# mLSTM scores over all 128 rows, from head-masked key copies in six rooms

**Profile.** One profiled execution on the slowest core, in us unless ns is written; L12 is line 12 of the kernel. 1 busy time (PEld: TensorE's weight loads), 2 busy tenths in 40 slices (PEclk: granted clock), 3 DMA queues, 4 the chain that ended last, 5 costly groups with the idle time before them and its releaser, 6 DMA issues.

```text
span 650.5 us, 13502 instructions
## 1 busy us (share of the span) xinstructions
PE 517.7 (80%) x4921; PEld 394.3 (61%) x4925; DVE 344.1 (53%) x1109; ACT 244.5 (38%) x522; POOL 196.4 (30%) x293
## 2 busy tenths in 40 slices
PE   3786999558884899688888999899958577799960
PEld 1455777445472899544756666666634476699960
DVE  3744388642750233274536666757673265566672
ACT  4746354353010665555523343334314123233310
POOL 5411022330045000651103333323227440407513
PEclk9997799758565999897999999999976587799985
DMA  8994000000002961110500111011102331134322
GB/s 288 267 323 133 1 2 1 2 1 1 0 26 75 99 74 35 50 29 2 196 2 2 11 26 17 3 18 18 18 9 41 102 73 33 46 110 128 100 73 78
DMA packets 117743, 40.87 MB, mean 63 GB/s; under 512 B 76880, under 2 KB 115152, under 8 KB 116944
## 3 DMA queue, kind: packets, MB, share of 16 engines
q1 hardware_dynamic: 114464, 33.52, 22.0%
q0 software_dynamic: 3072, 6.30, 3.4%
q10 hardware_dynamic: 144, 0.19, 0.1%
HBM read 23.68 MB, written 16.32 MB: 61 GB/s over the span
## 4 chain that ended last, share of the span: by engine, by line
PE 62%; DVE 15%; ACT 6%; issue 6%; POOL 6%; DMA 4%; SPq 0%; POOLq 0%; DVEq 0%; ACTq 0%
PE bank L1517 8%; PE bank L1533 4%; PE bank L1378 4%; PE bank L1161 3%; PE bank L1335 3%; PE bank L1283 3%; PE bank L1272 3%; PE bank L1440 3%; PE bank L1426 3%; PE bank L1320 3%; DVE first_max_of L1979 2%; PE bank L1361 2%; PE bank L1234 2%; POOL slot_rows L707 2%; PE bank L1177 2%
## 5 line engine op out<-in xcount | busy, mean ns | idle before, releaser
L973 ACT ACTIVATE score_room<-bank 128x1152 f32<-128x1152 f32 (+1 forms) x43 | 48.3, 1124 | 103.4 <-PE bank L1429 103.4
L740 POOL TENSOR_SCALAR_AFFINE_SELECT score_room<-score_room 128x256 f32<-128x256 f32 x128 | 48.0, 407 | 123.2 <-ACT score_room L973 123.1
L1517 PE MATMUL bank<-sel_room 128*128 128x128 f32 x424 | 62.2, 293 | 1.5 <-issue 1.5
L1517 PEld LDWEIGHTS bank<-sel_room 128*128 128x128 f32 x424 | 55.8, 205 | 3.9 <-issue 1.7
L1966 DVE TENSOR_REDUCE first_max_of<-bank 128x3 f32<-128x384 f32 (+1 forms) x43 | 23.9, 556 | 51.6 <-PE bank L1381 51.6
L762 POOL DMA_INDIRECT w_room<-part_outputs,f_rows x32 | 31.2, 975 | 41.4 <-DMA part_outputs<-sel_room 32.6
L754 POOL DMA_INDIRECT part_rows<-XN,f_rows x32 | 31.4, 983 | 40.5 <-DVE f_rows L1929 32.3
L1533 PE MATMUL bank<-ctxT,h_room 128*128 x212 | 36.3, 297 | 8.7 <-DVE h_room L2033 8.5
L1017 ACT ACTIVATE h_room<-bank 128x256 f32<-128x256 f32 x53 | 20.4, 384 | 56.6 <-PE bank L1517 56.5
L1979 DVE TENSOR_REDUCE first_max_of<-bank 128x3 f32<-128x768 f32 (+1 forms) x43 | 40.6, 944 | 0.0
L1533 PEld LDWEIGHTS bank<-ctxT,h_room 128*128 128x128 f32 x212 | 30.3, 206 | 10.7 <-issue 10.1
(11 more groups left out here) (303 smaller groups left out, 1193.6 us busy)
## 6 DMA issues: line engine op xcount, KB each, us to landing
w_room<-in_w SPq DMA_DIRECT2D x2, 2048.0 KB, 11.5
part_outputs<-sel_room SPq DMA_DIRECT2D x11, 256.0 KB, 2.3
scan_room<-in_w SPq DMA_DIRECT2D x1, 2048.0 KB, 8.7
part_rows<-OV SPq DMA_DIRECT2D x2, 960.0 KB, 9.4
w_room<-part_rows SPq DMA_DIRECT2D x6, 256.0 KB, 4.3
slot_rows<-OV SPq DMA_DIRECT2D x1, 1472.0 KB, 16.2
part_rows<-OV SPq DMA_DIRECT2D x1, 1472.0 KB, 7.5
score_room<-slot_rows SPq DMA_DIRECT2D x5, 256.0 KB, 4.3
```

What stands on the lines that cost most here:

```text
L740: last = pool.affine_select(cells, cells, [[0, 2], [1, P]], ALU.is_ge, 0.0, base=0, channel_multiplier=-1)
L973: act.activation(pT[:, v % RING, 0:n, :], banks(3, n)[:, :, 0:CUT], ACT.Exp, scale=-float(AD) ** -0.5).then_inc(e_p, 1)
L1517: last = pe.matmul(ps[n % 2][:, k * P:(k + 1) * P], w12_now[:, n % 2, k * P:(k + 1) * P], turned, start=True, stop=True)
```

**Old kernel.**

- median of 3 runs (lowest, highest): 652.21 us (650.21, 664.25)
- profiled execution, its own time: 652.19 us
- its span: 650.5 us
- mean granted TensorE clock: 0.864
- busy share of the span: PE, PEld, DVE, ACT, POOL: 80%, 61%, 53%, 38%, 30%
- chain of waits, share of the span: PE, DVE, ACT, POOL, DMA: 62%, 15%, 6%, 6%, 4%
- the stage's score matmuls, first and last start: 59.2 us, 117.4 us

**Task.**

```python
def _mlstm_head(q, k, v, ig, fg, eps=1e-06):          # one batch, one head: q, k, v are 256 x 32
    s, dh = q.shape
    log_f = jax.nn.log_sigmoid(fg)
    cs = jnp.concatenate([jnp.zeros((1, 1), log_f.dtype), jnp.cumsum(log_f, axis=0)], axis=0)
    log_d = jnp.where(jnp.tri(s, dtype=bool), (cs - cs.T)[1:, 1:] + ig.T, neg)
    m = jnp.max(log_d, axis=-1, keepdims=True)
    d = jnp.exp(log_d - m)
    c = q @ (k.T / jnp.sqrt(dh)) * d                   # the scores that the change touches
    n = jnp.maximum(jnp.sum(c, axis=-1, keepdims=True), jnp.exp(-m))
    return c / (n + eps) @ v
```

**Modification.** For every batch, GpSimd writes four copies of the batch's 128 x 256 keys, each multiplied by a column that is one in the rows of one head and zero in the others (a new constant of four columns). Both score matmuls of a round then take all 128 rows of the head's copy and all 128 rows of the normed x; the rows of the other heads add zeros. The copies go around six rooms, QM and the five of scan_room. Batch 0 is copied once the context is there, batches 1 and 2 after the scan layer's last output matmul, and each later one three batches ahead, in GpSimd's loop over batches before that batch's power. TensorE waits once per batch for the copies (b_keys), and GpSimd waits to reuse a room until the batch that had it has been scored.

```diff
-                        (..., ("prio", E), ("one_row", 1), ("half", 2)):
+                        (..., ("prio", E), ("one_row", 1), ("half", 2), ("head", NH)):
...
+        head_keys = [QM[:]] + [scan_room[:, i, :].rearrange("p (h s) -> p h s", h=NH) for i in range(5)]
...
+        KEYS_AHEAD = 3
...
 # gpsimd, after the last scale_and_offset of the layer's norm
+            def spread_keys(b):
+                if b >= len(head_keys):
+                    pool.wait_ge(b_sc, NH * (b - len(head_keys) + 1))
+                for h in range(NH):
+                    last = pool.tensor_scalar(head_keys[b % len(head_keys)][:, h, :], ctxT[:, b * S:(b + 1) * S], col("head")[:, h:h + 1],
+                                              None, ALU.mult)
+                last.then_inc(b_keys, 1)
+
+            pool.wait_ge(s_ctxT, 16)
+            spread_keys(0)
+            pool.wait_ge(a_out, C)
+            for b in range(1, KEYS_AHEAD):
+                spread_keys(b)
             pool.wait_ge(c_wsum, 1)
             pool.tensor_tensor(wn[:], wsum[:], power[:, 1:2].to_broadcast([P, E]), ALU.pow)
             for b in range(B):
+                if b + KEYS_AHEAD < B:
+                    spread_keys(b + KEYS_AHEAD)
                 if chunk_behind(b + 1) is not None:
                     rstd_of(chunk_behind(b + 1))
                 pool.wait_ge(pow_asked, b + 1)
...
 # tensor engine
             def b_scores(r):
                 b, h = divmod(r, NH)
-                row = slice(HD * h, HD * h + HD)
+                keys = head_keys[b % len(head_keys)][:, h, :]
                 i0 = b * S
+                if h == 0:
+                    pe.wait_ge(b_keys, b + 1)
...
-                pe.matmul(sk[:, 0:S], ctxT[row, i0:i0 + P], xt[row, i0:i0 + S], start=True, stop=True)
-                pe.matmul(sk[:, S:CUT], ctxT[row, i0 + P:i0 + S], xt[row, i0 + P:i0 + S], start=True, stop=True).then_inc(b_sc, 1)
+                pe.matmul(sk[:, 0:S], keys[:, 0:P], xt[:, i0:i0 + S], start=True, stop=True)
+                pe.matmul(sk[:, S:CUT], keys[:, P:S], xt[:, i0 + P:i0 + S], start=True, stop=True).then_inc(b_sc, 1)
...
+    put("head", (np.arange(P)[:, None] // HD == np.arange(NH)[None, :]).astype(np.float32))
```

More of the change, by code:

```diff
@@ L76, in _pack_columns @@
                         ("gq", 8), ("gk", 8), ("gv", 8), ("gbias", 1), ("thr", 1), ("rms", HD), ("bo", D),
-                        ("waffT", E), ("gateT", E), ("b2", D), ("prio", E), ("one_row", 1), ("half", 2)):
+                        ("waffT", E), ("gateT", E), ("b2", D), ("prio", E), ("one_row", 1), ("half", 2), ("head", NH)):
         COLS[name] = (at, width)
@@ L329, in build @@
         b_turned = sem("b_turned")
+        b_keys = sem("b_keys")
         b_sc = sem("b_sc")
```

**Predicted.** The prediction took TensorE to bound the mLSTM stage, losing at most 6.8 us to a low clock. It summed 652.2 - 5.5 (clock) + 0.5 (VectorE's gate chain) = 647.2 us, range 641.5 to 652.5, with 0.89 for within 2%.

**Outcome.** The changed kernel took 643.23 us (median of 4 runs, 641.18 to 643.54). The runs of the kernel before beside it were 650.21 to 664.25 us. That is 1.2% less, or 7.7 us of the profiled 652.19 us; later differences from a ratio are reckoned in the same way. Each kernel was traced in one execution. In the profiled executions the span fell from 650.5 to 641.8 us and the mean granted clock rose from 0.864 to 0.878.

The account below looks back on a forecast made before the run.

Parts of the forecast that it names:

- 5.5 us for the clock: mLSTM rounds: score matmuls over 128 rows keep or restore the full clock, returning about 5.5 of at most 6.8 us.
- Its rival: mLSTM stage: clock falls as before from TensorE's earlier work, copies slow VectorE some 3 us, ending at 655 us; no separate chance.
- that the masked copies neither shorten nor lengthen a round: mLSTM rounds: a 128-column matmul takes 292 ns over 32 rows, 287 over 128, so round length as such stays unchanged.
- The term that was set to zero: mLSTM rounds: effect of the masked copies on round length apart from the clock, taken as none.
- the sum's 647.2 us: Whole kernel: 652.2 us less 5.5 for the clock plus 0.5 for VectorE's gate chain.
- VectorE, ScalarE and GpSimd have room: mLSTM stage, four stretches shown: TensorE is busy all the time and bounds it, while these three engines have room.
- that the clock stays at 1.00 once value matmuls over 128 rows run beside the scores: mLSTM stage before the change: clock returns after the first value matmuls over 128 rows and is 1.00 from then on.
- the copies: GpSimd: 0.64 us per copy, 2.5 a batch; first three batches, 7.6 us, fit its 14.5 us wait, later ones beside its power.
- The 0.5 us put down for a delay of VectorE's gate chain: Just before the mLSTM stage: GpSimd's copies may slow VectorE's gate chain, at an estimated 0.5 us.

**Why the time fell, and where the prediction was right and wrong.**

**The main cause was foreseen: the clock.** The kernel got faster mainly because TensorE no longer fell to half clock in the first rounds of the mLSTM stage. Its granted clock went from 0.64, 0.50 and 0.89 in the three stretches from 59 to 80 us to 1.00 in each, and the first of GpSimd's powers, one for each batch, came 13.3 us after the stage's first round in place of 21.0 us. With the scores put back to 32 rows and all else of the change kept, the clock fell to 0.50 again, the first power came after 21.1 us, and the kernel took 652.77 us, a ratio of 1.0026 to the kernel before. With a filler, a matmul more in every round that nobody reads, the rounds over 128 rows were about as long as those over 32 (1.21 and 1.23 us); the clock stayed at 1.00 and the kernel took 645.74 us, 0.78% or 5.1 us below the kernel before, of 1.2% or 7.7 us for the change itself. The prediction had 5.5 us for the clock. Its rival, that the clock falls because of what TensorE did ahead of the rounds, did not come true: from 56 to 60 us TensorE was busy for 2.75 us in the changed kernel and for 2.78 us with the scores put back to 32 rows, and only with 32 rows did the clock fall in the rounds that followed.

TensorE was busy for all of the stretch in which it ran at 0.50, so idle time in it did not bring the clock down. The Trainium skill, in "TensorE: Matmul & The Clock Gate", Part 1, has the clock follow from how busy the engine has recently been. By the busy column of the profile this case does not agree, since it reads 7.00 of 7.00 us both at 0.50 and at 1.00. With all else of the change kept, the rows that the score matmuls use made the difference.

**Wrong: that the masked copies neither shorten nor lengthen a round.** The step compared the duration of one matmul of 128 columns, 292 ns over 32 rows and 287 ns over 128, and took a round to be the sum of such durations. The 292 ns mix both levels of the clock; at 1.00 it is 269 ns over 32 rows and 274 ns over 128 in the changed kernel, so for one matmul the comparison holds. But in the chain of waits, at a clock of 1.00, a round takes 1.23 us with 32 rows and 1.00 us with 128. The loss is at the change from 128 rows to 32, ahead of the scores (0.13 us), and at the one from 32 to 96, behind them (0.11 us). The timeline view (start us, us) of the kernel before has the weight load of the 256-column scores (L1161) start 0.15 us after the matmul ahead of it:

```profile
97.67 0.22 PE L1160 MATMUL bank<-neg_ji_b,ident_b 128*128 128x128 bf16 x1
97.82 0.29 PEld L1161 LDWEIGHTS bank<-XNT,ctxT 32*128 32x128 f32 x2
```

In the changed kernel the same load starts together with the matmul ahead of it:

```profile
62.87 0.22 PE L1182 MATMUL bank<-neg_ji_b,ident_b 128*128 128x128 bf16 x1
62.87 0.30 PEld L1183 LDWEIGHTS bank<-XNT,QM 128*128 128x128 f32 x2
```

So with 128 rows on both sides the load starts earlier than at the change from 128 to 32 rows. The changes between 96 and 128 rows, which every round has too, cost nothing that the chain shows: its steps of 128 columns there take 0.06 us in both kernels. The Trainium skill, in "TensorE: Matmul & The Clock Gate", Part 2, says that weight loads are pulled ahead of running matmuls under conditions, on row groups among others. The trace agrees that they are pulled ahead, as the load starts at 62.87 us beside a matmul that runs for 0.22 us from then on; the conditions themselves no run here shows.

The term that was set to zero measured about 2.6 us: 7.7 us for the change less 5.1 us with the rounds made as long as before. The two come from different comparisons, whose intervals overlap, so this split is an estimate. Another run points higher: with 128 rows in the last six batches alone, and the low clock of the first two as before, the kernel was 4.5 us faster (1.8 to 7.2 us). Whether that came from shorter rounds, or from a clock that other executions of the kernel before lose in the later batches, is open.

The changed kernel took 4.0 us less than the sum's 647.2 us, and this term is, by the estimate, the larger part of it. That the time still lay inside 641.5 to 652.5 us is owed to a wide range, and not to a complete sum.

**Why 32 shorter rounds gave about 2.6 us and not 32 x 0.23 = 7.4 us.** After the first power the stage's bound changed. The chain of waits by line, first of the kernel before from 70 to 100 us, then of the changed kernel from 58 to 112 us:

```profile
by line: PE bank L1161 35.7%; PE bank L1177 24.9%; PE bank L1162 13.2%; PE bank L1157 10.5%; PE bank L1186 7.8%; PE bank L1160 3.3%; PE bank L1159 3.3%; PE bank L1158 3.2%
by line: POOL hv L718 18.5%; DVE score_room L1725 11.4%; issue 8.7%; PE bank L1183 6.3%; DVE hh L1706 5.6%; DVE hh L1716 5.4%; DVE hq L1715 4.9%; DVE hq L1708 4.9%; DVE hv L1709 4.8%; PE bank L1184 2.9%; DVE hn L1704 2.8%; DVE hr L1705 2.8%
```

It was TensorE alone; now GpSimd's power and VectorE's normalisation set a batch's period. First to last power lie 45.5 us apart, and were 46.5 us apart. From 74 to 108 us TensorE waits for VectorE and ScalarE, which work on its results (us in total, times, longest); in the kernel before it did not, from 80 to 116 us:

```profile
PE bank L1179 <- DVE score_room L1725: 2.3, 4, 1.0
PEld bank L1179 <- ACT h_room L893: 2.1, 2, 1.2
PE bank L1179 <- ACT h_room L893: 0.8, 1, 0.8
```

So, by this reading, the shorter rounds are worth their 0.23 us only in the first two batches and at the end of the stage. The prediction's "VectorE, ScalarE and GpSimd have room" held at the old length of a round and not at the new one.

**Wrong: that the clock stays at 1.00 once value matmuls over 128 rows run beside the scores.** That was read from the one trace of before. With 128 rows in the first two batches alone it fell from 1.00 to 0.50 at about 90 us, in the middle of batches that had both, and was low until about 121 us; that kernel took 652.4 us. With the copies made and all scores over 32 rows it fell three times, at about 61, 78 and 109 us, the last two while TensorE was busy throughout (both stretches, the clock third from the end):

```profile
78.00:80.00 2.00, 2.00 (x10) 1.40 (x9) 1.83 (x7) 0.70 (x2) 0.00 (x0) 0.59 0.00 0
108.00:110.00 2.00, 2.00 (x12) 1.56 (x12) 1.93 (x5) 0.73 (x2) 2.00 (x2) 0.77 0.00 0
```

The size of the gain was not hurt by this, but the reading of the mechanism was: with scores over 32 rows this stage can lose the clock in its later batches too, so they need the full rows as the first ones do.

**Mis-sized, with no large effect seen: the copies.** They were put at 0.64 us each and took 0.98 us. The 12 ahead of the stage still fit, as GpSimd's wait there went from 14.5 to 3.9 us. With no copies at all, and so no masking, the loop of eight batches was 1.2 us shorter, and the whole kernel took 640.6 us, in an interval that overlaps that of the change, so a cost beyond 1.2 us is neither shown nor excluded. The 0.5 us put down for a delay of VectorE's gate chain, just before the stage, can't be told from the spread: the first round began between 57.9 and 60.4 us in the traces, with copies and without.

**Given back behind the stage.** The first matmul behind it came 9.2 us earlier (at 115.2 in place of 124.4 us), the end of the span 8.7 us. From that matmul to the next stage's first (the expert bias's) the kernel before took 21.6 us and the changed one 22.9 us, at nearly the same clock (0.53 and 0.52), with VectorE busy 10.3 and 11.5 us. There VectorE still has the end of the mLSTM to do: the last power began 2.0 us after that matmul before, and 3.3 us after it now. That this overlap is what takes the 1.3 us was not tried.

**What to carry to other kernels.**

A TensorE stage that is busy for all of its time and still runs at the lower clock is worth looking at for matmuls over few rows: operands padded to all 128 rows with zeros cost the engine hardly more time per matmul here (274 and 269 ns for 128 columns) and kept the clock up. Sum a round from the chain, not from the durations of its matmuls: going to 32 rows and back between neighbours cost 0.13 and 0.11 us here, which the durations of the 128-column matmuls do not show. And when the bounding engine gets faster, look up the next loop's period first: here the loop of VectorE and GpSimd took 6.84 us a batch (powers at 72.98 and, five batches on, 107.17 us), just under TensorE's 6.87 us before (from 83.86 to 90.73 us in its chain), so that from the first power to the last only 1.0 us was gained.

**What the runs showed of the hardware that was not expected.**

With 128 rows in the first two batches alone, the clock fell from 1.00 to 0.50 some way into the batches over 32 rows (at about 90 us), where TensorE had been idle for no more than 0.18 us, and returned at about 121 us. With 32 rows in all batches and the copies unused it fell a second and a third time, at about 78 and 109 us, in stretches in which TensorE was busy for 2.00 of 2.00 us. Matmuls over 128 rows held it at 1.00, although 96 of the rows of their keys were zeros. Two fillers over 128 rows in each of six rounds were, in the one execution traced, the longest of twelve, not enough to keep it.
